# Moving the ternary weights of the last layer from VectorE to GpSimd in a two-layer transformer kernel

## The chip, the cores and the metric

The kernel runs on one core of a Trainium2 chip. The metric is the device time of one execution in microseconds. The program is written with explicit semaphores: each engine (TensorE, VectorE, ScalarE, GpSimd, and the DMA queue of SyncE) runs its own list of instructions in order, and waits where its list says so.

## The reference, cut to what matters

Input x is 2 x 1024 rows of 256. Layer 0 adds to x an attention with 16 heads and a gated feed-forward layer with table weights. Layer 1, the back block of the kernel, is where the change lies:

```
xn = layernorm(x)
Xn = layernorm(xn) * gamma + beta
Q, K, V = split(Xn @ W_in + b_in);  K, V = rotary(K), rotary(V)
A = sum over rows of (K/|K|) * (V/|V|);  A = 0.5*A + 0.5
attention part = (A * Q) @ W_out + b_out + xn
t(w) = abs_mean(w) * (1 if w > 0.7*abs_mean, -1 if w < -0.7*abs_mean, else 0)
feed-forward part = relu(xn @ t(w_fc).T)^2 @ t(w_proj).T
out = x + attention part + feed-forward part
```

w_fc is 640 x 256 and w_proj 256 x 640; both ternary matrices are 128 x 1280 in the kernel's layout.

## The kernel before, in words

`build` runs three blocks one after the other: `front_block` (layer norm, feed-forward of layer 0), `heads_block` (the 16 heads), and `back_block` (all of layer 1, lines 1200 to 1910). Rows are handled in 16 tiles of 128 (T), in G = 4 groups of TG = 4 tiles; a batch b is two groups, 8 tiles (TB). The order of each engine's list is written out by hand at the end of its function.

The steps of the back block:

- **statistics, normalise** (VectorE, L1552 and L1571) make xn of a group from `acc`; the last instruction counts `norm`. **roots** (ScalarE, L1392) are the square roots between them.
- **transposes(g)** (TensorE, L1757) puts a group of xn into PSUM, **upper(g)** (ScalarE, L1402) takes the rounded high part out, **lower(g)** (VectorE, L1584) the rest. TensorE multiplies in split precision: high and low parts as separate products, so six matmuls of 512 columns for a tile of keys and values.
- **keys_values(g)**: TensorE computes tile t (L77 to L79, a helper) into one of three PSUM banks and so runs at most three tiles ahead of VectorE's eviction (L1599), which scales it, adds the bias and writes `kvs`. Tile 15 waits for the eviction of tile 12.
- **square_sums, norm_roots** (ScalarE, L1441 and L1446) give the norms of keys and values.
- **cross_products(b)** (GpSimd, L1502, L1503, L1505, L1507): four operations of 128x512; the first two read the keys and values, the other two work on their results with the table `sc`.
- **products(b)** (VectorE, L1630) overwrites the keys by keys times values, so it waits for the squares and for the first two cross products. **differences(b)** (L1637, L1639, L1642) follow, the last of them needing the fourth cross product, then **inverse_norms(b)** (L1647, L1650).
- **column_gate(b)** (TensorE, L1807, 48 matmuls of one column), **column_mix**, **gate_product** turn them into the gate of the batch, with VectorE's `column_sums` and `gated_weights` between them.
- **absolute_sums** (ScalarE, L1432) sums |w| of both matrices, into `wsum`; **weight_sums** (TensorE, L1796) adds over the partitions; **ternary_weights** (VectorE, L1605 to L1623) makes means, thresholds and the three-valued weights `w_ter`. The scratch tile `neg` lies in `ht_lo[0]`.
- **hidden(n)** and **outputs(n)** (TensorE, L1844 and L1867) are the feed-forward layer; ScalarE (L1457, L1468), VectorE (L1682) and GpSimd (`hidden_lower`, L1514) square the hidden values and split them. Their first products need the ternary weights.
- GpSimd adds xn to `acc` (L1535, four operations of 128x1024, counted by `res_done`), and later a row c (`add_row`, L1521), which waits for all four. `add_output` (VectorE) and the stores end the kernel.

GpSimd's list before: small constant matrices, `w_lo` (L1530), the four additions of xn, the tables `sc` and `cos2` (L1537 to L1541), cross_products(0), cross_products(1), then `hidden_lower` and `add_row`. VectorE's list in the middle: ..., lower(1), normalise(3), keys_values(0), lower(2), keys_values(1), lower(3), ternary_weights, keys_values(2), products(0), differences(0), inverse_norms(0), keys_values(3), column_sums(0), ... ScalarE's: ..., query_weights, upper(1), roots(3), upper(2), absolute_sums, upper(3), square_sums, ... TensorE's: ..., keys_values(0), transposes(2), keys_values(1), weight_sums, transposes(3), keys_values(2), keys_values(3), a wait for the ternary weights, column_gate(0), hidden(0), ...

Of the kernel before, what the change touches and what calls it, by code (L numbers as in the profile page):

```python
# [14 lines left out]
F32 = mybir.dt.float32  # L15
F32R = mybir.dt.float32r
I32 = mybir.dt.int32
ALU = mybir.AluOpType
# [1203 lines left out]
def back_block(nc, w_in_d, b_q_d, b_kv_d, w_out_d, b_out_d, gb_d, w_fc_d, w_proj_d, cos_d, sin_d, out,  # L1222
# [8 lines left out]
    with ExitStack() as ctx:  # L1231
# [3 lines left out]
        def sem(name):  # L1235
            return ctx.enter_context(nc.semaphore(name))
# [92 lines left out]
        wsum_done = sem("b_wsum_done")  # L1329
        wtot_done = sem("b_wtot_done")  # L1330
        wmean_done = sem("b_wmean_done")
        tern = sem("b_tern")
        wprod_done = sem("b_wprod_done")
        kv_proj = sem("b_kv_proj")
# [30 lines left out]
        def chunk(g):  # L1365
            return slice(g * TG, (g + 1) * TG)
# [24 lines left out]
        def _(act):  # L1391
# [67 lines left out]
            def hidden_upper(n):  # L1459
                act.wait_ge(h_done, n + 1)  # L1460

                if n >= 2 * HT:
                    act.wait_ge(y_done, 2 * (n // HT - 1))
                if n == 0:
                    act.wait_ge(wsum_done, 2)
                if n == HT:
                    act.wait_ge(tern, 5)
                act.activation(ht_hi[n // HT % 2][:, n % HT, :], h32[:, n % 3, :], ACT.Copy).then_inc(hh_done, 1)  # L1468

            roots(0)  # L1470
# [2 lines left out]
            upper(0)  # L1473
            roots(2)
            query_weights()
            upper(1)
            roots(3)
            upper(2)
            absolute_sums()
            upper(3)  # L1480
            for g in range(G):
                square_sums(g)
# [12 lines left out]
        @block.gpsimd  # L1495
        def _(pool):
            def cross_products(b):

                k, v = kvs[b][:, :, 0:D], kvs[b][:, :, D:2 * D]
                pool.wait_ge(kv_done, TB * (b + 1))  # L1500
                wait(pool, diff, 3 * b)
                pool.tensor_tensor(xa[:, :, :], k[:, :, 0:R], v[:, :, R:2 * R], ALU.mult).then_inc(cross, 1)  # L1502
                pool.tensor_tensor(xb[:, :, :], k[:, :, R:2 * R], v[:, :, 0:R], ALU.mult).then_inc(cross, 1)  # L1503
                pool.wait_ge(cross, 4 * b + 2)
                pool.tensor_tensor(xa[:, :, :], xa[:, :, :], xb[:, :, :], ALU.add).then_inc(cross, 1)  # L1505
                pool.wait_ge(cross, 4 * b + 3)
                pool.tensor_tensor(xa[:, :, :], xa[:, :, :], sc[:, :, :], ALU.mult).then_inc(cross, 1)  # L1507

            def hidden_lower(n):
                pool.wait_ge(hh_done, n + 1)  # L1510
                if n == 0:
                    pool.wait_ge(tern, 5)
                g = n // HT % 2
                pool.tensor_tensor(ht_lo[g][:, n % HT, :], h32[:, n % 3, :],  # L1514
                                   ht_hi[g][:, n % HT, :].bitcast(F32), ALU.subtract).then_inc(hl_done, 1)

            def add_row(g):
                t = acc[:, chunk(g), :]
                pool.wait_ge(res_done, G)
                pool.wait_ge(crow_done, g // 2 + 1)  # L1520
                pool.tensor_tensor(t, t, c_row[:, g // 2, :].unsqueeze(1).to_broadcast([P, TG, D]),  # L1521
                                   ALU.add).then_inc(cadd_done, 1)

            pool.memset(ones[:, :], 1.0).then_inc(ones_done, 1)
            for a in (0, R):
                pool.tensor_tensor(m_sum[:, a:a + R], ident[:, 0:R], ident[:, R:2 * R], ALU.add).then_inc(mats_done, 1)
            pool.tensor_scalar(m_dif[0:R, 0:R], ident[0:R, 0:R], 1.0, None, ALU.mult).then_inc(mats_done, 1)
            pool.tensor_scalar(m_dif[0:R, R:2 * R], ident[0:R, 0:R], -1.0, None, ALU.mult).then_inc(mats_done, 1)
            pool.wait_ge(wih_done, 1)
            pool.tensor_tensor(w_lo[:, :, :], w_g[:, :, D:3 * D], w_hi[:, :, :].bitcast(F32),  # L1530
                               ALU.subtract).then_inc(wil_done, 1)
            pool.wait_ge(norm, G)
            for g in range(G):
                t = acc[:, chunk(g), :]
                pool.tensor_tensor(t, t, xn[:, chunk(g), :], ALU.add).then_inc(res_done, 1)  # L1535
            pool.wait_ge(tables_in, 32)
            pool.tensor_tensor(sc[:, :, :], cos[:, :, :], sin[:, :, :], ALU.mult).then_inc(trig, 1)  # L1537
            pool.tensor_tensor(cos2[:, :, :], cos[:, :, :], cos[:, :, :], ALU.mult).then_inc(trig, 1)
            pool.tensor_tensor(xa[:, :, :], sin[:, :, :], sin[:, :, :], ALU.mult).then_inc(trig, 1)
            pool.wait_ge(trig, 3)  # L1540
            pool.tensor_tensor(cos2[:, :, :], cos2[:, :, :], xa[:, :, :], ALU.subtract).then_inc(trig, 1)  # L1541
            pool.wait_ge(trig, 4)
            cross_products(0)
            cross_products(1)
            for n in range(NH):
                hidden_lower(n)
                if n >= 8 and n % 2 == 0 and (n - 8) // 2 < G:
                    add_row((n - 8) // 2)

        @block.vector  # L1550
        def _(dve):
# [48 lines left out]
                                             scalar=scale[:, t:t + 1], in1=b_kv[:, :],  # L1600
                                             op0=ALU.mult, op1=ALU.add).then_inc(kv_done, 1)

            def ternary_weights():

                dve.wait_ge(wtot_done, 1)  # L1605
                dve.tensor_scalar(wmean[:, :], small[:, 0:2], 1.0 / NW, 1e-5, ALU.mult,
# [1 line left out]
                dve.wait_ge(wmean_done, 1)  # L1608
                dve.tensor_scalar(thr[:, :], wmean[:, :], 0.7, None, ALU.mult)
                dve.tensor_tensor(wprod[:, 0:1], wmean[:, 0:1], wmean[:, 0:1], ALU.mult).then_inc(wprod_done, 1)  # L1610
                dve.tensor_scalar(nthr[:, :], wmean[:, :], -0.7, None, ALU.mult).then_inc(tern, 1)
                dve.wait_ge(wprod_done, 1)
                dve.tensor_tensor(wprod[:, 1:2], wprod[:, 0:1], wmean[:, 1:2], ALU.mult).then_inc(wprod_done, 1)
                dve.wait_ge(tern, 1)
                neg = ht_lo[0][:, :, :].rearrange("p a b -> p (a b)")
                for m in range(2):
                    s = slice(m * HT * D, (m + 1) * HT * D)
                    dve.tensor_scalar(neg[:, s], w_raw[:, m, :], nthr[:, m:m + 1], None,  # L1618
                                      ALU.is_lt).then_inc(tern, 1)
                    dve.wait_ge(tern, 2 * m + 2)  # L1620
                    dve.scalar_tensor_tensor(out=w_ter[:, m, :], in0=w_raw[:, m, :], scalar=thr[:, m:m + 1],
                                             in1=neg[:, s].bitcast(F32), op0=ALU.is_gt,
                                             op1=ALU.subtract).then_inc(tern, 1)  # L1623

            def products(b):

# [81 lines left out]
            lower(1)  # L1708
            normalise(3)
            keys_values(0)  # L1710
            lower(2)
            keys_values(1)
            lower(3)
            dve.wait_ge(small_in, SMALL)
            ternary_weights()
            keys_values(2)
            products(0)
            differences(0)
# [30 lines left out]
        def _(pe):  # L1749
# [123 lines left out]
            setup()  # L1873
            transposes(1)
            keys_values(0)
            transposes(2)
            keys_values(1)
            weight_sums()
            transposes(3)
            keys_values(2)  # L1880
            keys_values(3)
            pe.wait_ge(tern, 5)
            pe.wait_ge(tlo_done, KT * G)
            column_gate(0)
            hidden(0)
# [133 lines left out]
```

## Time and profile before

| what | value |
|---|---|
| median of 3 runs | 1274.4 us (1272.83 to 1274.72) |
| the profiled execution's own time | 1277.39 us |
| its span, first to last instruction | 1275.7 us |
| TensorE busy | 1175.7 us (92%) |
| VectorE, ScalarE, GpSimd busy | 969.0, 958.7, 954.7 us |
| mean granted TensorE clock | 0.962 |
| back block | from about 1120.7 us to the end |

In the profile, PE is TensorE's matmuls, PEld its weight loads, DVE VectorE, ACT ScalarE, POOL GpSimd. A timeline row gives start and length in microseconds, engine, line, operation, the tile written and the tiles read with their shapes, and in brackets the idle time before it with what ended it. A row with x4 stands for four instructions in a row. The chain of waits is the work that ended last, followed back from the end of the program; the granted clock is 1.00 at 2.4 GHz and 0.50 at 1.2 GHz.

### The profile page before, as it was taken

What the parts mean: (1) busy time and instruction counts of PE and PEld (TensorE: products, weight loads), DVE (VectorE), ACT (ScalarE), POOL (GpSimd) and SP (SyncE); (2) the same over time, 40 slices, a digit from 0 to 9 for tenths busy, and PEclk for the clock granted to TensorE, in tenths of its full rate; (3) what the DMA queues carried; (4) which work ended last, traced back from release to release, by engine and by line L of the source; (5) the groups of instructions that cost most, each with busy time, mean ns of one, the idle gap of its engine ahead of it and who ended that gap; (6) DMA issues with size and microseconds to landing.
All of it is one profiled execution on the core that took longest, in us unless ns stands there. A gap on an engine that the chain in (4) does not pass through costs nothing. (4 is left out here: it accounts for less than half of the span.)

```text
span 1275.7 us, 20950 instructions
## 1 busy us (share of the span) xinstructions
PE 1175.7 (92%) x6402; PEld 984.1 (77%) x6402; DVE 969.0 (76%) x2068; ACT 958.7 (75%) x2036; POOL 954.7 (75%) x953
## 2 busy tenths in 40 slices
PE   2899999869999999999999999999999999857976
PEld 2688788657888888888888888888888887645876
DVE  4887322267999999999989999999999997478524
ACT  1778522248999999999999999999999999626411
POOL 1644332369999999999999999999999998325543
PEclk9999999978999999999999999999999999878788
DMA  6355400001011011010110101101101100030001
GB/s 174 124 165 179 144 1 1 29 1 50 15 37 34 17 51 30 22 34 18 50 34 18 50 15 37 34 18 50 30 22 34 34 21 18 1 104 1 1 17 50
DMA packets 62669, 56.35 MB, mean 44 GB/s; under 512 B 7392, under 2 KB 50784, under 8 KB 62560
## 3 DMA queue, kind: packets, MB, share of 16 engines
q1 hardware_dynamic: 61840, 52.75, 13.8%
q10 hardware_dynamic: 720, 2.27, 0.5%
q8 instruction: 54, 0.88, 0.3%
q14 instruction: 55, 0.45, 0.1%
HBM read 36.13 MB, written 18.87 MB: 43 GB/s over the span
## 5 line engine op out<-in xcount | busy, mean ns | idle before, releaser
L947 POOL TENSOR_TENSOR a_g<-a_g,a_e 128x128 f32<-128x128 f32 (+7 forms) x256 | 361.9, 1430 | 5.4 <-ACT a_e L820 2.7
L1007 DVE CUSTOM_DVE_ANT_0 a_e<-a_scores,a_g 128x128 f32<-128x128 f32 (+7 forms) x256 | 189.9, 756 | 27.3 <-issue 13.6
L1036 DVE SCALAR_TENSOR_TENSOR a_rot_b<-a_bank,a_bias,a_sin 64x512 f32<-64x512 f32 x256 | 192.0, 750 | 3.7
L820 ACT ACTIVATE a_e<-a_e,a_nmax 128x128 f32<-128x128 f32 (+7 forms) x256 | 192.3, 778 | 0.0
L829 ACT ACTIVATE a_e<-a_g 128x128 f32<-128x128 f32 (+7 forms) x256 | 176.1, 688 | 13.0 <-POOL a_g L947 13.0
L1158 PE MATMUL a_bank<-ident,a_g 128*128 128x128 f32 x1152 | 170.2, 275 | 10.1 <-POOL a_g L947 4.0
L972 POOL TENSOR_TENSOR a_qk_lo<-a_rot_a,a_qk_hi 128x512 fp32r<-128x512 f32 x128 | 178.9, 1403 | 0.1
L811 ACT ACTIVATE a_g<-a_scores 128x128 f32<-128x128 f32 (+7 forms) x256 | 162.7, 651 | 17.7 <-PE a_scores L79 13.9
L962 POOL TENSOR_TENSOR a_rot_a<-a_rot_a,a_rot_b 128x512 f32<-128x512 f32 x128 | 165.4, 1292 | 11.8 <-DVE a_rot_b L1036 11.6
L1158 PEld LDWEIGHTS a_bank<-ident,a_g 128*128 128x128 f32 x1152 | 136.2, 141 | 24.0 <-POOL a_g L947 8.6
L77 PE MATMUL a_scores<-a_qk_hi 128*128 128x512 f32 (+3 forms) x384 | 144.2, 376 | 6.5 <-DVE a_top L1007 4.4
L79 PE MATMUL a_scores<-a_qk_hi,a_qk_lo 128*128 128x512 f32 (+3 forms) x384 | 132.7, 346 | 0.0
L78 PE MATMUL a_scores<-a_qk_lo,a_qk_hi 128*128 128x512 f32 (+3 forms) x384 | 132.5, 345 | 0.0
L1090 DVE SCALAR_TENSOR_TENSOR acc<-a_bank,a_rec,acc 128x256 f32<-128x256 f32 x256 | 106.3, 478 | 28.2 <-PE a_bank L1201 28.2
L77 PE MATMUL a_bank<-xt_hi,a_w_hi 128*128 128x512 f32 x256 | 108.3, 423 | 7.7 <-DVE a_rot_b L1036 4.1
L1033 DVE SCALAR_TENSOR_TENSOR a_rot_a<-a_bank,a_bias,a_cos 128x512 f32<-128x512 f32 x128 | 95.4, 745 | 13.9 <-PE a_bank L79 9.9
L1050 DVE TENSOR_TENSOR a_wt_lo<-a_bank,a_wt_hi 128x512 fp32r<-128x512 f32 x128 | 87.8, 686 | 21.7 <-ACT a_wt_hi L864 21.7
L79 PE MATMUL a_bank<-xt_hi,a_w_lo 128*128 128x512 f32 x256 | 102.9, 402 | 0.0
L78 PE MATMUL a_bank<-xt_lo,a_w_hi 128*128 128x512 f32 x256 | 102.8, 401 | 0.0
L939 POOL TENSOR_SCALAR_AFFINE_SELECT a_g<-a_g 128x128 f32<-128x128 f32 x256 | 74.8, 296 | 36.5 <-ACT a_g L811 35.2
L841 ACT ACTIVATE a_qk_hi<-a_rot_a 128x512 fp32r<-128x512 f32 x128 | 79.3, 634 | 19.5 <-POOL a_rot_a L962 18.4
L77 PEld LDWEIGHTS a_scores<-a_qk_hi 128*128 128x128 f32 x384 | 73.4, 191 | 13.9 <-POOL a_qk_lo L972 6.6
(220 smaller groups left out, 3091.0 us busy)
## 6 DMA issues: line engine op xcount, KB each, us to landing
v_scr<-f_v_out SPq DMA_DIRECT2D x64, 256.0 KB, 2.4
a_v<-v_scr SPq DMA_DIRECT2D x32, 512.0 KB, 4.1
a_raw<-in_w_qkv SPq DMA_DIRECT2D x16, 385.5 KB, 3.2
acc<-in_x SPq DMA_DIRECT2D x4, 512.0 KB, 8.9
f_raw_v<-in_w_qkv SPq DMA_DIRECT2D x16, 128.0 KB, 3.2
a_raw_o<-in_w_o SPq DMA_DIRECT2D x16, 128.0 KB, 2.0
out<-acc SPq DMA_DIRECT2D x8, 256.0 KB, 2.1
f_idx<-in_idx ACTq DMA_DIRECT2D x2, 688.0 KB, 9.8
```

The lines of the kernel that those rows point to most:

```text
L77: pe.matmul(out, whi, xhi, start=(i == 0), stop=False, **flags)
L78: pe.matmul(out, whi, xlo, start=False, stop=False, **flags)
L79: last = pe.matmul(out, wlo, xhi, start=False, stop=(i == n - 1), **flags)
L811: act.activation(g[:, j % 4, 0:(j + 1) * P], scores[j % 2][:, score_columns(j)], ACT.Sign).then_inc(sign_done, 1)
L820: act.activation(r, r, ACT.Exp, bias=nmax[:, w.batch, t:t + 1], scale=1.0).then_inc(exp_done, 1)
L829: act.activation(e[:, t % 4, 0:(t + 1) * P], g[:, t % 4, 0:(t + 1) * P], ACT.Abs, accum_out=den[:, w.batch, t:t + 1]).then_inc(sum_done, 1)
L947: pool.tensor_tensor(a, a, e[:, t % 4, 0:(t + 1) * P], ALU.mult).then_inc(mult_done, 1)
L962: pool.tensor_tensor(rot_a[:, m % 2, :], rot_a[:, m % 2, :], rot_b[:, m % 2, :], ALU.add).then_inc(rotsum_done, 1)
L972: pool.tensor_tensor(qk_lo[:, w.batch, mat, r], rot_a[:, m % 2, :], qk_hi[:, w.batch, mat, r].bitcast(F32), ALU.subtract).then_inc(qklo_do ...
L1007: dve.tensor_tensor_reduce(e[:, j % 4, 0:(j + 1) * P], scores[j % 2][:, score_columns(j)], g[:, j % 4, 0:(j + 1) * P], SCALE, 0.0, ALU.mul ...
L1036: last = dve.scalar_tensor_tensor(out=rot_b[b:b + 64, m % 2, :], in0=ps[a:a + 64, :], scalar=bias[a:a + 64, mat:mat + 1], in1=sin[a:a + 64 ...
L1158: last = pe.transpose(bank[:, (k - a) * P:(k - a + 1) * P], g[:, t % 4, k * P:(k + 1) * P], ident[:, :])
```

## The change

The thresholds are computed early, the three-valued weights are made by GpSimd in three operations for each matrix where VectorE took two, and GpSimd's four additions of xn move behind cross_products(0).

```diff
@@ scalar
                 if n == HT:
-                    act.wait_ge(tern, 5)
+                    act.wait_ge(tern, 6)
@@
             query_weights()
+            absolute_sums()
             upper(1)
             roots(3)
             upper(2)
-            absolute_sums()
             upper(3)
@@ gpsimd
                 if n == 0:
-                    pool.wait_ge(tern, 5)
+                    pool.wait_ge(tern, 6)
@@ after w_lo
-            pool.wait_ge(norm, G)
-            for g in range(G):
+            neg = ht_lo[0][:, :, :].rearrange("p a b -> p (a b)")
+            pool.wait_ge(thr_done, 1)
+            for m in range(2):
+                s = slice(m * HT * D, (m + 1) * HT * D)
+                pool.tensor_scalar(neg[:, s], w_raw[:, m, :], nthr[:, m:m + 1], None,
+                                   ALU.is_lt).then_inc(tern, 1)
+                pool.tensor_scalar(w_ter[:, m, :], w_raw[:, m, :], thr[:, m:m + 1], None,
+                                   ALU.is_gt).then_inc(tern, 1)
+                pool.wait_ge(tern, 3 * m + 2)
+                pool.tensor_tensor(w_ter[:, m, :], w_ter[:, m, :].bitcast(F32), neg[:, s].bitcast(F32),
+                                   ALU.subtract).then_inc(tern, 1)
+
+            def residual(g):
                 t = acc[:, chunk(g), :]
+                pool.wait_ge(norm, G)
                 pool.tensor_tensor(t, t, xn[:, chunk(g), :], ALU.add).then_inc(res_done, 1)
@@
             cross_products(0)
+            for g in range(G):
+                residual(g)
             cross_products(1)
@@ vector
-            def ternary_weights():
+            def weight_means():
@@
-                dve.tensor_scalar(nthr[:, :], wmean[:, :], -0.7, None, ALU.mult).then_inc(tern, 1)
+                dve.tensor_scalar(nthr[:, :], wmean[:, :], -0.7, None, ALU.mult).then_inc(thr_done, 1)
                 dve.wait_ge(wprod_done, 1)
                 dve.tensor_tensor(wprod[:, 1:2], wprod[:, 0:1], wmean[:, 1:2], ALU.mult).then_inc(wprod_done, 1)
-                dve.wait_ge(tern, 1)
-                neg = ht_lo[0][:, :, :].rearrange("p a b -> p (a b)")
-                for m in range(2):
-                    s = slice(m * HT * D, (m + 1) * HT * D)
-                    dve.tensor_scalar(neg[:, s], w_raw[:, m, :], nthr[:, m:m + 1], None,
-                                      ALU.is_lt).then_inc(tern, 1)
-                    dve.wait_ge(tern, 2 * m + 2)
-                    dve.scalar_tensor_tensor(out=w_ter[:, m, :], in0=w_raw[:, m, :], scalar=thr[:, m:m + 1],
-                                             in1=neg[:, s].bitcast(F32), op0=ALU.is_gt,
-                                             op1=ALU.subtract).then_inc(tern, 1)
@@
             keys_values(0)
+            weight_means()
             lower(2)
             keys_values(1)
             lower(3)
             dve.wait_ge(small_in, SMALL)
-            ternary_weights()
             keys_values(2)
@@ tensor
             keys_values(0)
+            weight_sums()
             transposes(2)
             keys_values(1)
-            weight_sums()
             transposes(3)
             keys_values(2)
             keys_values(3)
-            pe.wait_ge(tern, 5)
+            pe.wait_ge(tern, 6)
```

## Rows read from the trace of the kernel before

**Rows 1.** The chain of waits, back block: start us, length us, what

```profile
1159.91 1.90 DVE b_ht_lo L1618
...
1167.58 0.76 DVE b_kv L1599
1168.38 0.80 PE b_bank L77
...
1172.01 2.29 DVE b_kv L1630
...
1176.70 0.76 DVE b_kv L1599
...
1179.17 4.63 PE b_bank L1807 x48
```

**Rows 2.** GpSimd's timeline, back block

```profile
1132.44 2.35 POOL L1530 TENSOR_TENSOR b_w_lo<-b_w_g,b_w_hi 128x1024 fp32r<-128x1024 f32 x1 [10.25 <-ACT b_w_hi L1416]
1144.47 9.43 POOL L1535 TENSOR_TENSOR acc<-acc,b_xn 128x1024 f32<-128x1024 f32 x4 [9.68 <-DVE b_xn L1576]
1153.85 1.30 POOL L1537 TENSOR_TENSOR b_sc<-b_cos,b_sin 128x512 f32<-128x512 f32 x1
...
1158.60 1.29 POOL L1502 TENSOR_TENSOR b_xa<-b_kv 128x512 f32<-128x512 f32 x1
1159.86 1.26 POOL L1503 TENSOR_TENSOR b_xb<-b_kv 128x512 f32<-128x512 f32 x1
...
1194.54 1.51 POOL L1514 TENSOR_TENSOR b_ht_lo<-b_h,b_ht_hi 128x512 fp32r<-128x512 f32 x1 [0.20 <-ACT b_ht_hi L1468]
```

**Rows 3.** VectorE's timeline, back block

```profile
1132.70 3.21 DVE L1576 TENSOR_SCALAR b_xn<-acc,b_mv,b_rstd 128x256 f32<-128x256 f32 x4
...
1141.61 1.28 DVE L1584 TENSOR_TENSOR xt_lo<-b_bank,xt_hi 128x512 fp32r<-128x512 f32 x2
...
1147.51 0.75 DVE L1599 SCALAR_TENSOR_TENSOR b_kv<-b_bank,b_scale,b_b_kv 128x512 f32<-128x512 f32 x1 [1.14 <-PE b_bank L79]
...
1175.05 0.69 DVE L1639 TENSOR_TENSOR b_ub<-b_ub,b_cos 128x512 f32<-128x512 f32 x1
...
1194.92 1.67 DVE L1639 TENSOR_TENSOR b_ub<-b_ub,b_cos 128x512 f32<-128x512 f32 x1
```

**Rows 4.** ScalarE's timeline, back block

```profile
1138.40 1.06 ACT L1402 ACTIVATE xt_hi<-b_bank 128x512 fp32r<-128x512 f32 x2
...
1149.71 1.27 ACT L1432 ACTIVATE b_ht_hi<-b_w_raw 128x1280 fp32r<-128x1280 f32 x1
...
1165.55 0.21 ACT L1446 ACTIVATE b_norms<-b_squares 128x16 f32<-128x16 f32 x1
```

**Rows 5.** GpSimd's groups by form, whole span: busy us, mean ns | idle

```profile
L947 POOL TENSOR_TENSOR a_g<-a_g,a_e 128x1024 f32<-128x1024 f32 x32 | 76.7, 2397 | 0.2 <-ACT a_e L820 0.2
...
L947 POOL TENSOR_TENSOR a_g<-a_g,a_e 128x768 f32<-128x768 f32 x32 | 59.5, 1858 | 0.9 <-ACT a_e L820 0.9
...
L954 POOL TENSOR_SCALAR a_den_eps<-a_den 128x8 f32<-128x8 f32 x32 | 7.4, 231 | 4.4 <-ACT a_e L829 1.8
...
L354 POOL TENSOR_SCALAR f_ones_v<-f_bo 128x128 fp32r<-128x128 f32 x1 | 0.3, 298 | 0.1
```

**Rows 6.** GpSimd's timeline, front block

```profile
39.68 1.56 POOL L336 TENSOR_SCALAR f_cand<-f_bit,f_dlut,f_lut 128x344 f32<-128x344 int32 x2 [12.89 <-DVE f_bit L432]
```

**Rows 7.** Stretches: us; busy us of PE, PEld, DVE, ACT, POOL; granted clock; DMA, GB/s

```profile
1160.00:1168.00 8.00, 0.11 (x1) 0.00 (x0) 7.93 (x5) 5.21 (x21) 5.23 (x3) 0.68 0.00 0
1168.00:1172.00 4.00, 3.62 (x9) 2.88 (x10) 2.29 (x4) 3.06 (x12) 0.00 (x0) 0.50 0.00 0
...
1201.00:1204.00 3.00, 3.00 (x23) 2.97 (x23) 0.13 (x1) 0.39 (x1) 1.73 (x2) 0.50 0.02 5
```

**Rows 8.** TensorE's timeline, the last 16 matmuls of either gate

```profile
1182.56 1.24 PE L1807 MATMUL b_bank<-b_inv,b_ub 128*64 128x1 f32 x16
...
1202.17 1.86 PE L1807 MATMUL b_bank<-b_inv,b_ub 128*64 128x1 f32 x16
```

More of the change, by code:

```diff
@@ L1331, in back_block @@
         wmean_done = sem("b_wmean_done")
+        thr_done = sem("b_thr_done")
         tern = sem("b_tern")
```

## The prediction

> **What bounds the kernel now.** I read the chain of waits first, then each engine's timeline from 1130 to 1205 us, because everything the diff touches lies in the last 155 us (the back block). The chain in this stretch runs on VectorE [rows 1]. The reader is to see three things. VectorE makes the ternary weights from 1157.5 to 1167.6 (the first comparison, 1.90 us, stands there), and the eviction of key/value tile 8 comes only then, at 1167.58; TensorE idles from 1160 to 1168 [rows 7] and its next tile starts at 1168.38. Then come products(0) at 1172.01, three differences and the inverse norms, and the eviction of tile 12 at 1176.70. Last, column_gate(0) starts at 1179.17. From there TensorE is nearly always busy, and the later steps (hidden tiles, products(1), the second gate) all follow from that gate. So the price of this change is the shift of the start of column_gate(0), plus what TensorE's clock adds.
>
> GpSimd has time there: idle from 1134.8 to 1144.5, then the additions of the normalised rows, 9.43 us, the trigonometric tables from 1153.85, the cross products from 1158.60, the second of them from 1159.86 to 1161.12 [rows 2].
>
> **A price that decides: who holds whom.** L1639, a VectorE operation with two SBUF inputs, takes 0.69 us alone (1175.05) and 1.67 us (1194.92) [rows 3] where a GpSimd operation runs from 1194.54 to 1196.05 [rows 2]: it ends 0.54 us after that one's end, so it waited for it. Four L1576 take 3.21 us at 1132.70, where GpSimd's L1530, 128x1024, runs from 1132.44 to 1134.79; they end 1.1 us after that, so a 128x1024 operation holds them too. Evictions from PSUM are not held: the one at 1147.51 takes 0.75 us during the additions. So the two engines take turns, and a turn of GpSimd with a 128x1024 addition is 9.43/4 = 2.36 us.
>
> **The parts, one by one.**
> 1. absolute_sums moves ahead of upper(1) on ScalarE. It took 2.6 us (two of 1.27 and their reads, from 1149.71), and upper(1) stood at 1138.40 [rows 4], so upper(1) comes at 1141.0 and ends at 1142.1. VectorE begins lower(1) only at 1141.61 [rows 3]; its second half waits, and all behind it slips by 0.2 us. It was hidden work later, so nothing comes back.
> 2. weight_sums moves ahead of transposes(2): two small matmuls, 0.3 us on TensorE, moved and not added. VectorE evicts tile 3 by 1148.3 [rows 3], 1148.5 with the slip, and the sums are in PSUM by then. Five small operations of about 0.15 us follow; the threshold is there at 1149.1. One of them, the last product, has two SBUF inputs and races GpSimd's first comparison: if it loses, VectorE stands for one comparison. That costs nothing at the end, since VectorE will be waiting for GpSimd later anyway (5.).
> 3. VectorE loses about 10 us of ternary work. Tiles 8 to 11 are evicted as TensorE delivers them, and tile 11 is evicted by 1162.1 (from the last of three back-to-back tiles at 1160 plus one of 1.4 us and 0.75). TensorE runs tiles 11 to 14 through, to 1165.6, then tile 15 waits for the eviction of tile 12.
> 4. GpSimd gets four comparisons and two subtractions of 128x1280. A subtraction: 2.397 us for 1024 and 1.858 for 768 elements give 2.1 ns each, so 2.94 us for 1280 [rows 5]; two are 5.9. A comparison with one input is not in the trace on GpSimd. The nearest row is a TENSOR_SCALAR of 128x344 with scalars from SBUF, 1.56 us for two, 0.78 each [rows 6]. High end: 0.78 x 1280/344 = 2.9 us. Low end: the two small ones, 0.298 us for 128 and 0.231 for 8 elements [rows 5], give 0.56 ns each, so 0.94 us. I take the fixed part of the small one and the slope to the nearest row: (0.78 - 0.231)/336 = 1.63 ns, so 2.3 us. Four are 9.2, all six 15.1, with gaps 15.3. GpSimd starts at 1149.2 and is done at 1164.5. TensorE, ScalarE and hidden_lower(0) wait for the sixth step; none of them gets there before 1180, so these waits cost nothing.
> The Trainium skill, GPSIMD Engine Reference, section Engine selection, says that one-input operations run at roughly line rate; with the 1.03 cycles an element at 1.2 GHz of its section on elementwise work that is an estimate of 1.3 us each, 4 us less in all, and the forecast would be some 1282 instead of 1286.
> 5. The queue behind: tables 4.75 us (1153.85 to 1158.60), the first two cross products 2.5 us [rows 2]. The second is done at X = 1164.5 + 4.75 + 2.5 = 1171.8, where it was 1161.1. products(0) waits for it, as it overwrites the keys. ScalarE's squares, its other condition, are done at 1165.5 [rows 4]. So the start of products(0) hardly moves (1172.0 before), and all the time won in 3. goes into this wait.
> 6. Now the additions stand right behind cross_products(0), beside products(0) and differences(0), and GpSimd and VectorE take turns. If GpSimd gets the first turn: third cross product 1.3, products(0) 2.3, fourth 1.3, L1637 0.7, addition 2.36, L1639 0.7, addition 2.36, L1642 0.7, addition 2.36, product of norms 0.15, reciprocal 0.2. The eviction of tile 12 starts at X + 14.4. If VectorE gets it, two turns less stand ahead of the end: the fourth cross product is hidden behind L1637 and one addition falls behind the norms, X + 12.1. Before, the same steps took 4.7 us (1172.01 to 1176.70 [rows 1]), since GpSimd stood idle. The starts would be 0.02 us apart, so I take the middle, X + 13.3 = 1185.1, against 1176.70: +8.4.
> 7. TensorE then does tile 15 with an idle time of some 20 us behind it. After the idle 8 us of before, the granted clock was 0.50, 1.2 GHz [rows 7]; a tile then takes 2.8 us. Eviction 0.75 and tile 2.8: the gate starts at 1188.7, against 1179.1: +9.6. The gate itself ran at 2.4 GHz but for its end; its last 16 matmuls took 1.24 us, and the second gate's, at 1.2 GHz, 1.86 [rows 8, 7]. By that ratio, 4.63 us become 6.9: +2.3; the bounds are 0 and twice, +4.6. I take +2. Afterwards both versions are at 1.2 GHz alike.
>
> **Sum:** +9.6 + 2 = +11.6 us. Bounds: comparisons at 0.94 us, VectorE first and no clock cost: 11.6 - 5.4 - 1.2 - 2 = +3.0; comparisons at 2.9, GpSimd first, full clock cost: 11.6 + 2.4 + 1.2 + 2.6 = +17.8. Both ends at once are unlikely; +6 to +16 is this case's own range. The profiled execution took 1277.4 us around a span of 1275.7, 3.0 us above the median of 1274.4; I add the difference to the median: 1286.0.
>
> **Rivals.**
> A. The additions of 128x1024 don't hold VectorE (or hardly). Then products(0), differences and norms end at X + 4.7, tile 12 is evicted from 1176.5 as before, the gate starts 1 us late by the slow tile 15, and the clock adds 2: +3, 1277.4. Against it speaks L1576 at 1132.70, held by just such an operation. Chance 0.07.
> B. The other side: as A, and the comparisons cost 0.94 us. X is 1166.4, 5.4 us earlier, so 3.0 - 5.4 = -2.4, 1272.0, and down to -5.8 if TensorE's idle time of then some 6 us leaves the clock up (no 2 us on the gate, tile 15 in 1.4). The one mechanism is a GpSimd queue short enough, and not in VectorE's way, that products(0) starts before 1168; it decides from there. With turns taken no possible price of a comparison gives a gain, by step 6. For it: only the small rows. Chance 0.06.
> C. Comparisons dearer than the high end, because GpSimd handles each element's two outcomes apart. At five times the slope of 1.63 ns, 1280 elements take 10.6 us, X comes 33 us later and the time is about 1319. No row has a comparison on GpSimd, for or against. Chance 0.03. The Trainium skill, GPSIMD Engine Reference, section on elementwise cycle accounting, puts data-dependent branching at some 12 cycles an element.
> D. The forecast: turns taken, comparisons 0.9 to 2.9 us. Chance 0.80. The remaining 0.04 is for something on another queue, of either sign.
>
> **How the numbers follow.** 1286.0 is D's. The range 1277 to 1291 takes D's own range of 1280 to 1290 and A. A change under 0.2%, 2.5 us, can't be told from none here. Faster: B and a share of the rest, 0.07. Same: A's lower half and B's upper, and D's rim, 0.07. Slower: 0.86.
>
> **What would show it.** Right: the six ternary instructions on GpSimd between 1149 and 1165, about 2.3 us for a comparison; VectorE idle some 9 us before products(0); the operations L1637 to L1647 (numbers of before) stretched to 2 to 3 us each beside the additions; TensorE idle for 15 to 20 us before tile 15; granted clock 0.5 in the first gate. Wrong: products(0) before 1168, or differences of 0.7 us beside running additions, or a first gate that starts by 1180.

## The result, and the profile after

The changed kernel takes 1289.8 us (four runs, 1286.7 to 1294.1) against 1274.6: 1.2% more, the ratio 1.012 with a 95% interval of 1.0085 to 1.0154, or 11 to 20 us. The forecast was 1286.0, the range 1277 to 1291.

The two profiled spans are 1275.7 and 1288.3 us. They don't compare directly, since the code ahead of the back block, which is the same in both, took 1120.75 us in one execution and 1116.12 in the other. So all times below that are said to be "into the block" count from the start of GpSimd's first memset there. In these terms the block took 154.95 us before and 172.18 after, 17.2 more.

The chain of waits of the changed kernel, the lines that answer to [rows 1] (L1537 and L1539 are the comparisons, L1542 the subtraction, L1504 the second cross product, L1636 products, L1615 the eviction, L1813 the gate):

```profile
1144.15 3.52 POOL b_ht_lo L1537
1147.68 3.52 POOL b_w_ter L1539
...
1151.26 2.98 POOL b_w_ter L1542
1154.25 3.51 POOL b_ht_lo L1537
1157.76 3.51 POOL b_w_ter L1539
...
1161.34 2.89 POOL b_w_ter L1542
...
1170.12 1.23 POOL b_xb L1504
...
1171.44 3.40 DVE b_kv L1636
...
1184.36 0.76 DVE b_kv L1615
...
1185.16 0.79 PE b_bank L77
...
1188.09 8.41 PE b_bank L1813 x48
```

Up to products(0) the chain no longer runs on VectorE but through GpSimd's queue, and TensorE comes in only behind the eviction of tile 12. The second cross product ends at 1171.34, 55.2 us into the block, where it ended 40.4 into it before [rows 2]. VectorE's timeline in the same stretch (L1643, L1645, L1648 are the differences, L1653 the product of norms):

```profile
1171.44 3.38 DVE L1636 TENSOR_TENSOR b_kv<-b_kv 128x2048 f32<-128x2048 f32 x1 [13.74 <-POOL b_xb L1504]
1174.86 1.63 DVE L1643 TENSOR_TENSOR b_ub<-b_kv 128x512 f32<-128x512 f32 x1
1176.53 2.71 DVE L1645 TENSOR_TENSOR b_ub<-b_ub,b_cos 128x512 f32<-128x512 f32 x1
1179.27 2.71 DVE L1648 SCALAR_TENSOR_TENSOR b_ub<-b_xa,b_ub 128x512 f32<-128x512 f32 x1
1181.91 2.30 DVE L1653 TENSOR_TENSOR b_normp<-b_norms 128x8 f32<-128x8 f32 x1
```

VectorE first stands for 13.7 us, with all that it won by giving the ternary work away. Then operations of 0.69 us take 2.71, and one of eight elements a row takes 2.30, because GpSimd is at its additions:

```profile
1172.76 3.19 POOL L1508 TENSOR_TENSOR b_xa<-b_xa,b_sc 128x512 f32<-128x512 f32 x1
1175.91 10.59 POOL L1548 TENSOR_TENSOR acc<-acc,b_xn 128x1024 f32<-128x1024 f32 x4
```

The third effect is in the stretches (columns as in [rows 7]): TensorE stands for 24 us ahead of tile 15, these 20 among them, and runs at 1.2 GHz through the whole gate.

```profile
1165.00:1185.00 20.00, 0.00 (x0) 0.00 (x0) 13.42 (x7) 0.51 (x3) 19.69 (x12) 0.50 0.00 0
1188.10:1196.40 8.30, 8.30 (x47) 8.29 (x47) 0.75 (x1) 1.61 (x7) 5.02 (x4) 0.50 0.01 2
```

TensorE's timeline gives the first 32 matmuls of the first gate, before and after, and the last 16 after (those before are in [rows 8]):

```profile
1179.01 3.63 PE L1807 MATMUL b_bank<-b_inv,b_kv 128*128 128x1 f32 x32
...
1187.89 6.82 PE L1813 MATMUL b_bank<-b_inv,b_kv 128*128 128x1 f32 x32
1194.64 1.86 PE L1813 MATMUL b_bank<-b_inv,b_ub 128*64 128x1 f32 x16
```

Behind the gate the two kernels agree: from its end to the end of the span 91.9 us before, 91.8 after. So the block's 17.2 us are 13.5 for the later start of the gate (58.4 and 72.0 us into the block) and 3.8 for its length (4.63 and 8.41), less 0.1 behind it.

### The profile page after: what moved, and what is told of

It reads as the page before. It is cut to its first block and busy times, and to the rows that moved or that the text cites. A ratio compares the mean times of both kernels' runs of the same rounds, so it can differ in the third digit from the quotient of the medians.

```text
span 1288.3 us, 20952 instructions
## 1 busy us (share of the span) xinstructions
PE 1179.0 (92%) x6402; PEld 987.5 (77%) x6402; DVE 966.7 (75%) x2064; ACT 959.2 (74%) x2036; POOL 979.4 (76%) x959
## 5 line engine op out<-in xcount | busy, mean ns | idle before, releaser
L811 ACT ACTIVATE a_g<-a_scores 128x128 f32<-128x128 f32 (+7 forms) x256 | 162.8, 651 | 17.2 <-PE a_scores L79 13.6
L1033 DVE SCALAR_TENSOR_TENSOR a_rot_a<-a_bank,a_bias,a_cos 128x512 f32<-128x512 f32 x128 | 95.4, 745 | 13.7 <-PE a_bank L79 9.7
```

The costliest lines, as they stand in the source:

```text
L811: act.activation(g[:, j % 4, 0:(j + 1) * P], scores[j % 2][:, score_columns(j)], ACT.Sign).then_inc(sign_done, 1)
```

## The experiments

The theory has three terms: GpSimd's queue ahead of products(0), the turns that VectorE and GpSimd take, and TensorE's clock. The rivals are that one of them is all, or nothing. The table gives each kernel's profiled block; "gate start" is into the block, and the ratio is to the kernel before, with its interval. Block and gate are of one execution each, the ratio is of all. The intervals of e1, e4, e8 and e11 overlap with the changed kernel's, so what these four tell rests on where their traces differ, and not on the difference of medians; e2's interval is clear of it.

| kernel | gate start | gate length | block | ratio |
|---|---|---|---|---|
| before | 58.42 | 4.63 | 154.95 | |
| changed | 71.97 | 8.41 | 172.18 | 1.012 (1.0085 to 1.0154) |
| e1_adds_early | 67.80 | 8.41 | 168.20 | 1.0096 (1.0063 to 1.0129) |
| e2_vector_ternary | 62.50 | 5.26 | 158.17 | 1.0034 (1.0011 to 1.0057) |
| e4_fill | 71.93 | 4.73 | 168.39 | 1.0103 (1.0074 to 1.0132) |
| e8_short_turns | 69.18 | 5.40 | 165.17 | 1.0082 (1.005 to 1.0114) |
| e11_two_ops | 75.87 | 5.33 | 171.60 | 1.0165 (1.0134 to 1.0196) |
| e5_tern_later | 55.85 | 8.42 | 154.44 | 0.9988 (0.9965 to 1.0011) |
| e6_evict_first | 53.38 | 8.76 | 154.39 | 0.9987 (0.9964 to 1.0009) |
| e7_evict_fill | 53.43 | 6.57 | 151.68 | 0.998 (0.9959 to 1.0001) |
| e10_means_first | 53.97 | 7.23 | 151.46 | 0.999 (0.9971 to 1.0009) |

**e1: the additions out of the way.**

```diff
+            for g in range(G):
+                t = acc[:, chunk(g), :]
+                pool.wait_ge(norm, g + 1)
+                pool.tensor_tensor(t, t, xn[:, chunk(g), :], ALU.add).then_inc(res_done, 1)
             neg = ht_lo[0][:, :, :].rearrange("p a b -> p (a b)")
             pool.wait_ge(thr_done, 1)
...
             cross_products(0)
-            for g in range(G):
-                residual(g)
```

> The changed kernel, but each of GpSimd's four additions of normalised rows runs as soon as its group is normalised, ahead of the ternary work, instead of behind the first cross products. Theory (the additions take turns with VectorE's differences): the time from the end of the second cross product to the eviction of tile 12, 13.0 us in the changed kernel, falls to about 7.5, of which the turns with the third and fourth cross product are left; time about 5 us under the changed kernel's 1289.8, near 1284.5. Rival (only the length of GpSimd's queue ahead of products(0) counts, the additions cost nothing): 13.0 stays, time unchanged at 1290. If the additions hold VectorE's normalisation at the new place, up to 2 us are lost there.

The chain of e1 (L1633 products, L1640 to L1645 the differences, L1612 the eviction):

```profile
1173.64 3.39 DVE b_kv L1633
...
1177.05 1.65 DVE b_ub L1640
...
1178.72 0.70 DVE b_ub L1642
...
1179.45 0.69 DVE b_ub L1645
...
1180.37 0.76 DVE b_kv L1612
```

From the second cross product (end at 1173.55) to the eviction of tile 12 it is 6.8 us, against 13.0. The last two differences are back at 0.7; products and the first difference still stand for one cross product each. 6.2 us won there, 2.0 lost ahead of it: a group's normalisation, 3.21 us [rows 3], takes 5.23 beside an addition, so the queue as a whole comes later. The gate starts 4.2 us earlier and the median, 1287.1, is 2.7 lower, less than the 5 expected and not clear of the noise. The rival falls by the trace: the additions cost 6.2 us where the change put them, and 4.2 against this other place.

**e8: the same additions in smaller pieces.**

```diff
-                t = acc[:, chunk(g), :]
                 pool.wait_ge(norm, G)
-                pool.tensor_tensor(t, t, xn[:, chunk(g), :], ALU.add).then_inc(res_done, 1)
+                for t0 in (g * TG, g * TG + 2):
+                    t = acc[:, t0:t0 + 2, :]
+                    pool.tensor_tensor(t, t, xn[:, t0:t0 + 2, :], ALU.add).then_inc(res_done, 1)
```

`add_row` waits for eight additions then.

> The changed kernel with its four additions of 128x1024 cut into eight of 128x512 at the same place. Theory (a VectorE operation with two SBUF inputs waits for the one GpSimd operation that runs, however long it is): each of the three turns beside the additions shrinks from about 2.1 us of waiting to about 1, so the 13.0 us from the second cross product to the eviction of tile 12 fall to 9.5 to 10.5, and the time by about 3 us to 1287. Rival (VectorE waits for all of GpSimd's additions that are queued, or the slowing is by sharing bandwidth): 13 us stay, or grow by the overhead of four more operations.

VectorE's timeline in e8:

```profile
1177.02 1.63 DVE L1644 TENSOR_TENSOR b_ub<-b_kv 128x512 f32<-128x512 f32 x1
1178.68 1.63 DVE L1646 TENSOR_TENSOR b_ub<-b_ub,b_cos 128x512 f32<-128x512 f32 x1
1180.35 1.63 DVE L1649 SCALAR_TENSOR_TENSOR b_ub<-b_xa,b_ub 128x512 f32<-128x512 f32 x1
1181.91 1.22 DVE L1654 TENSOR_TENSOR b_normp<-b_norms 128x8 f32<-128x8 f32 x1
```

Each turn fell from 2.71 to 1.63 us, and the 13.0 us to 9.8, with the same amount of work on GpSimd. So VectorE waits for the one operation that runs, and a queue of them is let in one at a time; an even sharing of a bandwidth would not have shortened the 13.0. The block is 7.0 us shorter, not 3: 2.8 by the start of the gate, 3.0 because the clock rose within the gate this time (5.40 us), and 1.2 behind it, where the second gate ran faster as well:

```profile
1210.44 6.48 PE b_bank L1813 x48
...
1206.35 4.73 PE b_bank L1814 x48
```

(the changed kernel, then e8). The theory accounts for the 2.8 alone. One profile doesn't show whether the edit or chance brought the other 4.2, which come with the clock.

**e4: TensorE kept busy.**

```diff
+                    if t == T - 1:
+                        for _ in range(130):
+                            pe.matmul(small[:, 128:512], xt_hi[:, 0, 0:P], w_hi[:, 0, 0:384], start=True, stop=True)
```

> The changed kernel with 130 matmuls of 384 columns on TensorE ahead of tile 15, whose results nobody reads, to fill its idle time of 24 us. Theory (the clock is a term of its own of about 5 us): granted clock 1.00 at tile 15 and in the first gate, tile 15 in 1.5 us instead of 2.9, the gate in about 4.7 instead of 8.4, time 1284.5 to 1285.5, if the filling ends before VectorE is ready. Rival (the late start of the gate is all): gate times the same or hidden, 1289 to 1290. Second rival (the clock is nearly all of the loss): under 1280.

The stretches and the chain of e4:

```profile
1165.00:1185.00 20.00, 19.66 (x112) 19.34 (x110) 12.14 (x5) 1.02 (x4) 19.69 (x12) 1.00 0.00 0
1185.00:1193.00 8.00, 6.32 (x54) 6.03 (x54) 3.65 (x6) 4.29 (x17) 6.72 (x5) 0.96 0.01 3
```

```profile
1186.68 0.50 PE b_bank L77
...
1188.34 4.73 PE b_bank L1816 x48
```

At 2.4 GHz tile 15 takes 1.7 us, not 2.9, and the gate 4.73, not 8.41. The gate starts at the same time into the block, since VectorE is ready 1.2 us later here. Most of that is no work of the filling: tile 3 ran at a granted clock of 0.56 and then 0.50 in this execution, where the changed kernel's ran at 0.98 and then 0.50, so the threshold came and GpSimd started 0.9 us later. So 3.7 us came back in the gate; the median, 1287.1, is 2.7 lower, again not clear of the noise. Both rivals fall: by the trace the clock is a term of its own of about 4 us, and by the median not the main one.

**e2: the ternary work back on VectorE.** TP is the six-instruction block of the diff; the waits for `tern` are for 4.

```diff
@@ gpsimd
-            (TP)
@@ vector
             dve.wait_ge(small_in, SMALL)
+            ternary_weights((0, 1))
             keys_values(2)
```

> The changed kernel with the ternary weights back on VectorE in four operations at their old place; early sums and thresholds and the additions behind the first cross products stay. Theory (GpSimd's 20 us of ternary work ahead of the cross products is what sets products(0)): products(0) no longer waits for GpSimd, TensorE's 24 us of idling go back to some 10, and nearly all is given back; the ternary work now takes turns with additions of 2.4 us instead of cross products of 1.3, at most 4 us more, less 2.5 for the thresholds that are ready early: 1274 to 1278. Rival (the place of the additions is the main cost): 1282 or more.

VectorE's timeline in e2:

```profile
1128.19 5.60 DVE L1580 TENSOR_SCALAR b_xn<-acc,b_mv,b_rstd 128x256 f32<-128x256 f32 x4
...
1161.44 3.52 DVE L1628 SCALAR_TENSOR_TENSOR b_w_ter<-b_w_raw,b_thr,b_ht_lo 128x1280 fp32r<-128x1280 f32 x1
...
1171.72 2.76 DVE L1644 TENSOR_TENSOR b_ub<-b_kv 128x512 f32<-128x512 f32 x1
```

The median is 1278.8, 0.8 above the top of what was expected, and 11 us under the changed kernel. Moving the work back gives most of the loss back. The gate still starts 4.1 us later than before, and that is again turns: the last ternary operation and the first difference stand beside additions, 3.52 and 2.76 us, where they took 1.55 and 0.69 before. The tables, which GpSimd now computes early, hold a normalisation (5.60 us, 3.21 before), and that uses up what the early thresholds save. The block is 3.2 longer and not 4.1, as the second gate took 4.73 us where it took 6.31 before, and the first 0.6 more.

**e3, e9, e12: what one instruction costs on GpSimd.** All three are the kernel before with extra instructions on GpSimd behind `w_lo`, where it idled, and their results are read by nobody. Only the price of the instructions is read from them, not the kernel's time.

```diff
+            pool.tensor_scalar(lo1[:, 0:N1], w_raw[:, 0, :], gb[:, 0:1], None, ALU.is_gt).then_inc(probe, 1)
+            pool.tensor_scalar(lo1[:, N1:2 * N1], w_raw[:, 0, :], gb[:, 0:1], None, ALU.mult).then_inc(probe, 1)
+            pool.tensor_scalar(kv1[:, 0:N1], w_raw[:, 0, :], 0.04, None, ALU.is_gt).then_inc(probe, 1)
+            pool.tensor_scalar(kv1[:, N1:2 * N1], w_raw[:, 0, :], 0.04, None, ALU.mult).then_inc(probe, 1)
+            pool.tensor_scalar(kv1[:, 2 * N1:3 * N1], w_raw[:, 0, :], gb[:, 0:1], None, ALU.mult).then_inc(probe, 1)
```

> The kernel before, with five GpSimd operations of 128x1280 with one input in its idle time behind w_lo; their results are not used. In this order: is_gt with a scalar from SBUF into fp32r, mult with a scalar from SBUF into fp32r, is_gt with a constant into f32, mult with a constant into f32, mult with a scalar from SBUF into f32. If the comparison is what costs (3.5 us in the changed kernel), the two is_gt take 3.5 and the three mult about 2.3. If the scalar from SBUF costs, the third and fourth are short; if the fp32r output does, the third to fifth are. If none of these, all take 3.5 and it is the price of any one-input operation with a scalar.

GpSimd's groups by form in e3, the dearest first (L1538 and L1540 are is_gt, L1539, L1541 and L1542 mult):

```profile
L1538 POOL TENSOR_SCALAR b_ht_lo<-b_w_raw,b_gb 128x1280 fp32r<-128x1280 f32 x1 | 3.5, 3547 | 0.0
L1539 POOL TENSOR_SCALAR b_ht_lo<-b_w_raw,b_gb 128x1280 fp32r<-128x1280 f32 x1 | 3.5, 3540 | 0.0
L1542 POOL TENSOR_SCALAR b_kv<-b_w_raw,b_gb 128x1280 f32<-128x1280 f32 x1 | 3.5, 3520 | 0.1
L1541 POOL TENSOR_SCALAR b_kv<-b_w_raw 128x1280 f32<-128x1280 f32 x1 | 3.5, 3452 | 0.1
L1540 POOL TENSOR_SCALAR b_kv<-b_w_raw 128x1280 f32<-128x1280 f32 x1 | 3.4, 3445 | 0.1
```

All the same within 0.1 us: neither the comparison, nor the scalar from SBUF, nor fp32r costs. A one-input instruction with one operation, a comparison or a multiplication, takes 3.5 us here, more than the two-input subtraction of that width (2.9). Next, the width, and the form of the prediction's nearest row:

```diff
+            for n in (128, 320, 344, 640, 1024, 1280):
+                pool.tensor_scalar(kv1[:, at:at + n], w_raw[:, 0, 0:n], gb[:, 0:1], None, ALU.mult).then_inc(probe, 1)
+                at += n
+            pool.tensor_scalar(kv1[:, at:at + 344], w_raw[:, 1, 0:344], gb[:, 0:1], gb[:, 1:2], ALU.mult,
+                               ALU.add).then_inc(probe, 1)
```

> The kernel before, with seven one-input multiplications on GpSimd in its idle time, results unused: 128, 320, 344, 640, 1024 and 1280 elements with one scalar from SBUF, then 344 elements with two scalars and two operations in one (the form of the nearest row of the prediction, but with f32 input). If the price is proportional, 1280 take 3.5, 640 1.8, 344 1.0, 320 0.9 and 128 about 0.4 us, and the prediction's row of 0.78 us for 344 was of a cheaper kind, its integer input or its two operations; if the price an element grows with the width, 344 take 0.78 here too.

The same view of e9 (L1538 one operation, L1540 two):

```profile
L1538 POOL TENSOR_SCALAR b_kv<-b_w_raw,b_gb 128x1280 f32<-128x1280 f32 x1 | 3.5, 3542 | 0.0
...
L1538 POOL TENSOR_SCALAR b_kv<-b_w_raw,b_gb 128x344 f32<-128x344 f32 x1 | 1.1, 1140 | 0.0
...
L1540 POOL TENSOR_SCALAR b_kv<-b_w_raw,b_gb 128x344 f32<-128x344 f32 x1 | 0.6, 644 | 0.0
```

One operation on 344 elements takes 1.14 us, two take 0.64. The price of one operation is 2.57 ns an element above that width, (3.542 - 1.140)/936, and much the same below it (0.68 us for 128 elements; 320 took as long as 344). The row that the prediction priced by, 0.78 us for 344 [rows 6], has two operations and belongs to the cheaper kind.

The trace of the kernel before had a row of the dearer kind, a multiplication alone:

```profile
1121.48 0.38 POOL L1527 TENSOR_SCALAR b_m_dif<-ident 64x64 f32<-64x64 f32 x1
```

With its neighbour L1528 (0.36) and the 0.231 us for 8 elements [rows 5], also one operation, it gives 2.4 to 2.7 ns an element, an estimate of 3.3 to 3.7 us for 1280. The measured 3.53 lies in it.

The cheap pair suggested a mend:

**e11: a second operation in the comparisons.**

```diff
-                pool.tensor_scalar(neg[:, s], w_raw[:, m, :], nthr[:, m:m + 1], None,
-                                   ALU.is_lt).then_inc(tern, 1)
+                pool.tensor_scalar(neg[:, s], w_raw[:, m, :], nthr[:, m:m + 1], 1.0,
+                                   ALU.is_lt, ALU.mult).then_inc(tern, 1)
```

and the same for is_gt.

> The changed kernel with a second operation in each of GpSimd's four comparisons, a multiplication by 1.0, which leaves the result as it is. In e9_widths 344 elements took 1.14 us with one operation and 0.64 with two. Theory (an instruction with two operations takes another, faster path on GpSimd, whatever the operations): by 0.298 us for 128 and 0.644 for 344 elements, 1280 take about 2.1 to 2.2 us, not 3.52; GpSimd's second cross product is done 5.3 to 5.7 us earlier, everything behind it shifts as much, and the time is about 5.5 us under the changed kernel's: 1284. Rival (the fast path is not taken for a comparison, or the 0.64 came from the other data): 3.5 us each stay, 1290.

```profile
L1539 POOL TENSOR_SCALAR b_w_ter<-b_w_raw,b_thr 128x1280 fp32r<-128x1280 f32 x2 | 9.2, 4610 | 0.0
L1537 POOL TENSOR_SCALAR b_ht_lo<-b_w_raw,b_nthr 128x1280 fp32r<-128x1280 f32 x2 | 9.2, 4608 | 14.0 <-DVE b_nthr L1627 14.0
```

The theory of e11 falls: 4.61 us each, not 2.1, and 1294.9 us. It still tells something: the queue grew by 4 x 1.09 = 4.4 us, the gate started 3.9 us later, and the median rose by 5.1, with intervals that overlap. What GpSimd's queue loses ahead of products(0), the kernel loses. (Here the first gate took 5.33 us and the second 4.73, so the clock hid the shift in this one profile.) e12 asks which pairs are fast:

```diff
+            pool.tensor_scalar(kv1[:, 0:N1], w_raw[:, 0, :], gb[:, 0:1], gb[:, 1:2], ALU.mult,
+                               ALU.add).then_inc(probe, 1)
+            pool.tensor_scalar(kv1[:, N1:2 * N1], w_raw[:, 0, :], gb[:, 0:1], gb[:, 1:2], ALU.mult,
+                               ALU.mult).then_inc(probe, 1)
+            pool.tensor_scalar(kv1[:, 2 * N1:3 * N1], w_raw[:, 0, :], gb[:, 0:1], gb[:, 1:2], ALU.add,
+                               ALU.mult).then_inc(probe, 1)
```

> The kernel before, with three GpSimd instructions of 128x1280 in its idle time, results unused, each with two scalars from SBUF and two operations: mult and add, mult and mult, add and mult. In e9_widths mult and add took 0.64 us for 344 elements; in e11_two_ops a comparison and mult took 4.61 for 1280. Theory (only the pair mult and add has a fast path): about 2.1 us, then 4.6 and 4.6. Rival (every pair of arithmetic operations is fast, only comparisons are not): 2.1 three times. Second rival (width counts: wide instructions lose the fast path): 4.6 three times.

```profile
L1537 POOL TENSOR_SCALAR b_kv<-b_w_raw,b_gb 128x1280 f32<-128x1280 f32 x1 | 1.6, 1598 | 0.0
L1541 POOL TENSOR_SCALAR b_kv<-b_w_raw,b_gb 128x1280 f32<-128x1280 f32 x1 | 1.4, 1444 | 0.0
L1539 POOL TENSOR_SCALAR b_kv<-b_w_raw,b_gb 128x1280 f32<-128x1280 f32 x1 | 1.4, 1433 | 0.0
```

All three arithmetic pairs are fast, even faster than the 2.1 expected. The first rival holds as far as it was tried: pairs of a multiplication with an addition or another multiplication are fast, one operation alone is not, and a comparison followed by a multiplication is not either. The pairs of e11 differ from these also by a constant as second scalar and by the fp32r output. Neither need make an instruction slow: L354 of the kernel before, mult and add with two constants into fp32r, took 0.298 us for 128 elements [rows 5], where one operation took 0.68 in e9. No run has a comparison with both scalars from SBUF.

**e5, e6, e7, e10: what the change was after, by another way.** VectorE can evict tiles 8 to 11 early without GpSimd's help, if its own ternary work goes to where VectorE waits. All four keep the early sums and thresholds, leave the additions at their old place and the ternary work on VectorE in four operations. e5 is shown against the kernel before, e6 against the changed kernel.

```diff
@@ e5_tern_later, vector
             dve.wait_ge(small_in, SMALL)
-            ternary_weights()
             keys_values(2)
+            ternary_weights((0, 1))
             products(0)
```

> The kernel before with the early sums and thresholds of the change, the additions at the old place, and the ternary weights on VectorE behind keys_values(2) instead of ahead of it. There VectorE waits 3.5 us for ScalarE's squares anyway. Theory (what binds products(0) is then the squares, at 165.5 less 120.75 = 44.8 us into the block, and the rest of the ternary work): products(0) starts at 46 to 48 us into the block, 51.3 before; the gate some 3 us earlier, but TensorE idles about 8 us right ahead of tile 15 and the gate, so the gate at 1.2 GHz takes up to 3.8 us more: between -3 and +1, 1271 to 1275. If the clock did not matter: 1271.

products(0) started 47.4 us into the block, 51.3 before, the gate 2.6 us earlier, but it ran at 1.2 GHz and took 8.42 us. The ratio is 0.9988, not told from 1.

```diff
@@ e6_evict_first, vector
             keys_values(2)
-            products(0)
-            differences(0)
-            inverse_norms(0)
+            ternary_weights((0,))
             keys_values(3)
+            products(0)
+            differences(0)
+            inverse_norms(0)
+            ternary_weights((1,))
@@ gpsimd
+            pool.wait_ge(inv_done, 2)
             cross_products(1)
@@ tensor
-            pe.wait_ge(tern, 6)
             pe.wait_ge(tlo_done, KT * G)
             column_gate(0)
+            pe.wait_ge(tern, 2)
```

with TensorE's wait for all four ahead of outputs(0).

> As e5_tern_later, but only the first matrix is made behind keys_values(2), keys_values(3) comes ahead of products(0), and the second matrix is made behind inverse_norms(0), beside the first gate; the cross products of the second batch wait for the inverse norms. TensorE then has all 16 tiles done by about 46 us into the block. Theory: the gate starts at 51.5 to 53, against 58.4 before; TensorE idles 5 to 6 us ahead of it; if the clock falls in that time the gate takes 8.4 us, net -2 to -3 (1271 to 1272), if not -6 (1268). Rival (the tail is bound elsewhere, by the squares of the second batch or by hidden_lower): no gain, 1274.

The gate starts 5.0 us earlier than before and takes 8.76 us, 4.1 more. Nearly all is lost to the clock, after an idle time of 5.7 us, and the ratio, 0.9987, is not told from 1.

```diff
@@ e7_evict_fill, tensor
+            for _ in range(26):
+                pe.matmul(small[:, 128:512], xt_hi[:, 0, 0:P], w_hi[:, 0, 0:384], start=True, stop=True)
             pe.wait_ge(tlo_done, KT * G)
             column_gate(0)
```

> As e6_evict_first, with 26 matmuls of 384 columns behind tile 15 whose results nobody reads, some 4.5 us, to bridge TensorE's idle time ahead of the first gate. Theory (clock): granted clock 1.00 into the gate, gate in 4.7 us: 3 us less than e6 if e6's gate is slow, else the same.

The chain of e7 at its gate, and the stretches:

```profile
1174.15 6.57 PE b_bank L1814 x48
```

```profile
1174.20:1177.00 2.80, 2.80 (x24) 2.80 (x24) 2.76 (x2) 1.24 (x5) 2.80 (x2) 0.92 0.01 3
1177.00:1180.70 3.70, 3.70 (x26) 3.67 (x26) 0.12 (x1) 0.00 (x0) 3.54 (x3) 0.50 0.00 0
```

The filling carried 2.4 GHz into the gate, but the clock fell within it: the gate is 2.2 us shorter than in e6, not the 3 or more that were expected. The ratio to the kernel before is 0.998 (0.9959 to 1.0001), which is the lowest here and still not told from 1.

```diff
@@ e10_means_first, gpsimd, on top of e7
             pool.wait_ge(norm, G)
+            pool.wait_ge(thr_done, 1)
```

> As e7_evict_fill, but GpSimd's additions also wait for the threshold, so that they don't hold VectorE's small operations on the means (2.4 us there in e7). Theory: GpSimd's second cross product comes some 4 us later, at about the time ScalarE's squares are done, and VectorE's evictions come 2.4 us earlier, so products(0) starts 1 to 2.4 us earlier and the time falls by as much, to 1268.5 to 1270. Rival: the cross products now set products(0), and nothing is won or 1 to 2 us lost.

Nothing was won, as its rival said (0.999, with 1 in the interval): products(0) started 48.3 us into the block, 48.4 in e7. The small operations are free of turns, but VectorE's evictions then wait for TensorE, and the later tables and cross products hold the ternary work and products(0).

## Why the prediction was right, and where it was off

- **The mechanism and the sign were right.** By its steps 5 to 7, VectorE's won time would go into a wait for the second cross product, the additions would take turns with the differences, and tile 15 and the gate would run at 1.2 GHz. The trace shows all three, and e2, e8 with e1, and e4 each take one of them away and get time back, in e2 by the medians too, in the others by their traces. Rivals A and B, that the additions don't hold VectorE, fell with the stretched operations in the changed kernel's own trace, and with e8.
- **Steps 1 to 3.** GpSimd could start 28.4 us into the block by the prediction; it started at 28.0.
- **Step 4 was mis-sized.** It put a comparison at 2.3 us, between 0.9 and 2.9. It takes 3.53, above the high end. Four times 1.2 makes 4.9 us, less small gains elsewhere: the second cross product ended at 55.2 us into the block, and 51.05 was forecast. The subtraction, 2.94 by its rows, took 2.94. The step failed by taking the nearest row by width and scalars, where the number and kind of operations decide (e9, e12), and by a high end that was proportional to that same row and so of the same kind; L1527 of the kernel before would have given 3.3 to 3.7. So the outcome is not quite D, which had comparisons of 0.9 to 2.9 us. It lies between D and C, and not for C's reason, as a multiplication costs the same as a comparison (e3).
- **The skill's line rate.** The Trainium skill, GPSIMD Engine Reference, section Engine selection, calls one-input operations roughly line-rate. The prediction's estimate from it was 1.3 us for 1280 elements. For pairs of arithmetic operations the trace comes near to that, 1.43 to 1.60 us in e12; the comparisons of this change, 3.53, are more than twice as dear, and the measurement decides.
- **Step 6 was right in mechanism, and in size by luck.** Forecast 13.3 us, the middle between two orders, measured 13.0. GpSimd had the first turn, for which the step said 14.4: that sum was 1.4 too high, and the middle made up for it. Each turn took 2.71 us, where the sum had 3.06, an operation of 0.7 plus an addition of 2.36, so the two overlap somewhat. The Trainium skill, GPSIMD Engine Reference, section Key points, names contention with VectorE instructions that have two inputs from SBUF or run in a two-port mode. The trace agrees: the held L1645, L1648 and L1653 have two inputs from SBUF, and the evictions from PSUM took their 0.75 us beside running GpSimd operations.
- **Step 7 was half right.** Eviction and tile 15 took 3.73 us, 3.6 forecast. The gate's clock cost 3.8, forecast 2 within 0 to 4.6; e4 gave 3.7 of it back. The step took its ratio, 1.86 to 1.24, from the last 16 matmuls, where the clock had already fallen in part before; the first 32 lose more, 3.63 us to 6.82. The 2 was below the 2.3 that even this ratio gave.
- **The sum.** Forecast 11.6; the block grew by 17.2, the medians by 15.2. The first is above the prediction's own +6 to +16, the second just within it, and part of that is the spread between executions. Of the missing 5.6 us in the block, 4.2 are the comparisons' and 1.8 the gate's, with the turns 0.3 the other way.

## What to carry to other kernels

Before work moves to an engine that idles, look at what stands behind it in that engine's queue, and at what it will run beside: here 20 us of GpSimd work pushed the one operation that VectorE needed, and four harmless additions became costly by their place. On GpSimd, price an instruction by a row with the same number and kind of operations, not only the same width. Where GpSimd and VectorE must overlap, short GpSimd operations cost VectorE less than long ones.

## What was not expected of the hardware

- On GpSimd, a one-input instruction of 128x1280 takes 3.4 to 3.5 us with one operation, 4.6 with a comparison and a multiplication, and 1.4 to 1.6 with two arithmetic operations and scalars from SBUF. A multiplication alone costs more than two in one instruction.
- Whether TensorE's clock stays up through the 48 one-column matmuls of the gate varied between kernels with nearly the same lead: 4.73 us in e4 and 6.57 in e7, both started at 2.4 GHz, and 8.41 in e1 against 5.40 in e8, both started at 1.2. The second gate took 4.73 us in e2, e8 and e11 and 6.48 in the changed kernel. What decides it is open.
- The blocks ahead, the same code in every kernel, ended between 1115.1 and 1121.2 us in the profiled executions. That is more than most of the effects here, so they were read by times into the block.
